# The last stage's eight gated sums as whole fp32 products: hi and lo parts of the gated factor and of the output weights removed, the weights in one transfer

## The chip, the cores and the metric

The kernel runs on all 8 cores of one Trainium2 chip. Every core runs the same program on half of one sequence, without exchange between cores. The metric is device time in microseconds of the slowest core; the time given is the median of three runs.

## The reference, cut to what matters

Two layers over x of shape (4, 1024, 256), fp32. The first is causal attention plus a linear map. The second adds three things to its input: the input itself, a feed-forward net with 4-bit weights, and a cumulative-sum attention whose gated part ends the program:

```python
    def _L1_attn_ref(x, w_qkv, w_swiglu, w_out):          # D 256, DFF 1024
        ...
        y = jax.nn.sigmoid(q) * (kv_cum / (w_cum + 1e-06))
        uv = y @ w_swiglu.T
        u, g = jnp.split(uv, 2, axis=-1)
        return x + u * jax.nn.silu(g) @ w_out.T

    def _L1_ffn_ref(x, ...):                              # width 2048
        ...
        gelu = jnp.tanh(0.7978845608028654 * (gate + 0.044715 * gate ** 3)) * gate * 0.5 + gate * 0.5
        inter = gelu * up
        out = jnp.einsum('tn,hn->th', inter, Wd)
```

## The kernel before, in words

A core owns 512 rows of tokens (CW = 512, four tiles of 128). The program has three parts: projections, first-layer attention, and `phase_b`, which holds the second layer and is the last part. `phase_b` runs 24 steps, numbered u. Steps 0 to 15 (MF = 16) are the feed-forward net: each makes 128 of its 2048 inner columns. Steps 16 to 23 (MU = 8) are the gated part of the attention: each makes 128 of its 1024 columns. In parallel with the first 16 steps, the same loop does the cumulative sums (`layer1` on TensorE, `gated_mean` on VectorE) that give y, which step 16 needs.

A step goes through these hands:

- `up_gate(u)`, TensorE: up and gate columns, 12 products of 512 columns into two PSUM banks. Each fp32 factor is split into a hi and a lo part of type fp32r, and `three` (lines 55, 56, 57) issues hi·hi, lo·hi and hi·lo.
- `gate(u)`, ScalarE (line 1512): Gelu or Silu of the gate columns into the ring `gg`, which has three slots.
- `times_up(u)`, VectorE (line 1709): times the up columns; the result is f, in the same slot.
- `sum_out(u)`, TensorE: adds f times the step's output weights into the 512x256 output in PSUM, four token tiles with f as the stationary operand and 256 columns of weights moving.

`sum_out` has two forms. For steps 0 to 15 it multiplies the fp32 f and the fp32 weights (`whole`) as they are: four matrix products (line 1664), which the trace records as eight. For steps 16 to 23 it uses `three` on hi and lo parts: 12 products of 256 columns. Those parts have to be made. `f_hi` (ScalarE, line 1520) copies f to fp32r, and `f_lo` (GpSimd, line 1464) subtracts that copy from f; for step 23 VectorE subtracts instead (line 1786). The output weights `w_out` (1024x256, 1 MB) come in two transfers of 512 KB into `raw_out` (line 1442); each half is split by `out_hi` (ScalarE, line 1524, in steps 15 and 17) and `out_lo` (GpSimd, line 1470). The second transfer reuses `raw_out`, so it waits until the first half is split. The first waits for `v_summed`, because `raw_out` is also the scratch `sqp` of the cumulative part.

The order on TensorE is written out by the loop: `up_gate(u)`, then `sum_out(u - 2)` (SUM_LAG = 2). So steps 17 to 23 of up_gate alternate with sums, and the last three sums stand one behind the other with no up_gate between them. `up_gate(u)` waits for f of step u - 2. Behind the last sum VectorE adds the residual in two halves (line 1790), each released by `rows_summed`, and SyncE sends each half out.

Of the kernel before, what the change touches and what calls it, by code (L numbers as in the profile page):

```python
# [1349 lines left out]
STEPS = MF + MU  # L1350
FRING, SPLIT_RING = 3, 2
SUM_LAG = 2
# [13 lines left out]
CUM_K_AT, CUM_V_AT, QUOT_AT, MUL_AT = EXP_AT + 1, EXP_AT + 2, EXP_AT + 3, EXP_AT + 6  # L1366
OUT_HI_AT = {15: 0, 17: 1}

ORDER = list(range(STEPS))


def split_before(u):
    return sum(step >= MF for step in ORDER[:u])

# [5 lines left out]
def phase_b(nc, w_out, packed, out, kept, early):  # L1380
    with ExitStack() as ctx:
# [8 lines left out]
        qkvh, qkvl, swh, swl, ring, xfh, xfl = (early[n] for n in ("qkvh", "qkvl", "swh", "swl", "ring", "xfh", "xfl"))  # L1390
        woh, wol = early["out_weights"]

# [7 lines left out]
        yh, yl = xh, xl  # L1400
        fh, fl = (kept["ks"][:, 0, i, :].rearrange("p (s n) -> p s n", s=SPLIT_RING) for i in range(2))
        early["down"] = sb("down", [P, DOWN_RING, NIBBLES, CW])
# [4 lines left out]
        rk, rq, rp = early["at"][:, :, :], roots[:, 0:1, :], roots[:, 1:2, :]  # L1407
        raw_out = sb("raw_out", [P, MU // 2, E])
        sqk, sqq = wc, kc
        sqp = raw_out[:, :, :].rearrange("p m e -> p (m e)").rearrange("p (k s) -> p k s", k=KE)  # L1410
        mean = sb("mean", [P, P])
# [5 lines left out]

        fixed, wout_hi, wout_lo = sem("fixed"), sem("wout_hi"), sem("wout_lo")
        wout_in = [sem(f"wout_in{i}") for i in range(2)]
        kq_ready, kq_copied, squared = sem("kq_ready"), sem("kq_copied"), sem("squared")  # L1420
# [4 lines left out]
        yh_done, yl_done = sem("yh_done"), sem("yl_done")  # L1425
        act_done, f_done, fh_done, fl_done = (sem(n) for n in ("act_done", "f_done", "fh_done", "fl_done"))
        ug_ready = early["ug_ready"]
        prefix_ready, prefix_added = sem("prefix_ready"), sem("prefix_added")
        last_fl_done, rows_summed = sem("last_fl_done"), sem("rows_summed")
        summed, residual, oo_done, oo_out = sem("summed"), sem("residual"), sem("oo_done"), sem("oo_out")  # L1430
# [3 lines left out]
        @block.sync  # L1434
        def _(sp):
            def load_out(i):

                if i == 0:
                    sp.wait_ge(v_summed, KE)
                else:  # L1440
                    sp.wait_ge(wout_lo, 1)
                sp.dma_start(raw_out[:, :, :], w_out[i * DFF // 2:(i + 1) * DFF // 2, :].rearrange("(k p) n -> p k n", p=P))\
                  .then_inc(wout_in[i], 16)

            for i in range(EARLY_LOADS, SLICES):
                load_slice(sp, early, packed, i)
            for i in range(2):
                load_out(i)
            for i in range(2):
                sp.wait_ge(oo_done, i + 1)  # L1450
                sp.dma_start(out[2 * i * P:2 * (i + 1) * P, :].rearrange("(t p) e -> p t e", p=P),
                             oo[:, 2 * i:2 * i + 2, :]).then_inc(oo_out, 16)
            sp.wait_ge(oo_out, 2 * 16)

        @block.gpsimd
        def _(pool):
# [3 lines left out]

            def f_lo(u):
                pool.wait_ge(fh_done, split_before(u) + 1)
                slot = split_before(u) % SPLIT_RING
                nc.gpsimd.tensor_tensor(fl[:, slot, :], gg[:, u % FRING, :], f32(fh[:, slot, :]), ALU.subtract)\
                  .then_inc(fl_done, 1)

            def out_lo(i):
                pool.wait_ge(wout_hi, i + 1)
                r = slice(i * MU // 2, (i + 1) * MU // 2)
                nc.gpsimd.tensor_tensor(wol[:, r, :], raw_out[:, :, :], f32(woh[:, r, :]), ALU.subtract).then_inc(wout_lo, 1)  # L1470

            attention_lo(nc, pool, early, (early["ah"],), (early["al"],), NI - 1)
            lo_of_slice(nc, pool, early, EARLY_SLICES)
            for u in range(STEPS):
                if u == Y_AT:
                    pool.wait_ge(yh_done, 1)
                    nc.gpsimd.tensor_tensor(yl[:, :, :], qq[:, :, :], f32(yh[:, :, :]), ALU.subtract).then_inc(yl_done, 1)
                if u - 1 in DEQUANT_AT:
                    lo_of_slice(nc, pool, early, DEQUANT_AT[u - 1])
                if ORDER[u] >= MF and u < STEPS - 1:  # L1480
                    f_lo(u)
                if u == 0:

                    pool.wait_ge(early["rows_scaled"], 2 * TC)
                    own = x1[:, TC * OWN:TC * OWN + TC, :].rearrange("p t (m e) -> p t m e", e=NIBBLES)
                    nc.gpsimd.tensor_tensor(own, own, xn[:, :, :, :].rearrange("p t e m -> p t m e"), ALU.add).then_inc(residual, 1)
                if u == LN_P_AT:
                    norm_scales(nc, pool, early, kept["half"], 0, 1)
                    rms_scales(nc, pool, early, kept["half"], 0, 1)
                if u in OUT_HI_AT:  # L1490
                    out_lo(OUT_HI_AT[u])

        @block.scalar
        def _(act):
# [10 lines left out]
            def gate(u):  # L1505
                act.wait_ge(ug_ready, u + 1)
                if u >= FRING:
                    if ORDER[u - FRING] < MF:
                        act.wait_ge(summed, u - FRING + 1)
                    else:  # L1510
                        act.wait_ge(fl_done, split_before(u - FRING) + 1)
                nc.scalar.activation(gg[:, u % FRING, :], ps[:, BANK_UG + 2 * (u % 2), :],  # L1512
                                     ACT.Gelu_apprx_tanh if ORDER[u] < MF else ACT.Silu).then_inc(act_done, 1)

            def f_hi(u):
                act.wait_ge(f_done, u + 1)
                k = split_before(u)
                if k >= SPLIT_RING:
                    act.wait_ge(summed, place(MF + k - SPLIT_RING) + 1)
                nc.scalar.activation(fh[:, k % SPLIT_RING, :], gg[:, u % FRING, :], ACT.Copy).then_inc(fh_done, 1)  # L1520

            def out_hi(i):
                act.wait_ge(wout_in[i], 16)
                nc.scalar.activation(woh[:, i * MU // 2:(i + 1) * MU // 2, :], raw_out[:, :, :], ACT.Copy).then_inc(wout_hi, 1)

            attention_hi(nc, act, early, (early["ah"],), NI - 1)
            for u in range(STEPS):
                if u and ORDER[u - 1] >= MF:
                    f_hi(u - 1)
                if u == Y_AT:  # L1530
# [29 lines left out]
                if u == EXP_AT + 1:  # L1560
                    act.wait_ge(exp_done, KE + 2)
                    nc.scalar.activation(qq[:, :, :], qq[:, :, :], ACT.Copy, bias=1.0).then_inc(quotient, 1)
                if u in OUT_HI_AT:
                    out_hi(OUT_HI_AT[u])
            f_hi(STEPS - 1)

        @block.tensor
        def _(pe):
# [77 lines left out]
            def sum_out(u):  # L1646
                if ORDER[u] < MF:
                    pe.wait_ge(f_done, u + 1)
                elif u < STEPS - 1:
                    pe.wait_ge(fl_done, split_before(u) + 1)  # L1650
                else:
                    pe.wait_ge(last_fl_done, 1)
                if u == 0:
# [3 lines left out]
                if step < MF:  # L1657
# [3 lines left out]
                    whole = early["down"][:, step // QUARTER % DOWN_RING, step % 2, (step // 2 % 2) * E:(step // 2 % 2) * E + E]  # L1661
                    for t in range(TC):
                        r = slice(t * P, t * P + P)
                        mm = nc.tensor.matmul(ps[:, BANK_OUT + t // 2, (t % 2) * E:(t % 2) * E + E], gg[:, u % FRING, r], whole,  # L1664
                                              start=u == 0 and t % 2 == 0, stop=False, skip_group_check=True)
                    mm.then_inc(summed, 1)
                    return
                if step in (MF, MF + MU // 2):
                    pe.wait_ge(wout_lo, 1 if step == MF else 2)
                hi, lo = woh[:, step - MF, :], wol[:, step - MF, :]  # L1670
                slot = split_before(u) % SPLIT_RING
                for t in range(TC):
                    r = slice(t * P, t * P + P)

                    mm = three(nc, ps[:, BANK_OUT + t // 2, (t % 2) * E:(t % 2) * E + E], fh[:, slot, r], fl[:, slot, r],
                               hi, lo, False, u == STEPS - 1, skip_group_check=True)
                    if u == STEPS - 1 and t % 2:
# [19 lines left out]
        def _(dve):  # L1697
# [69 lines left out]
            for u in range(STEPS):  # L1767
# [15 lines left out]

            slot = (MU - 1) % SPLIT_RING
            dve.wait_ge(fh_done, MU)
            nc.vector.tensor_tensor(fl[:, slot, :], gg[:, (STEPS - 1) % FRING, :], f32(fh[:, slot, :]), ALU.subtract)\
              .then_inc(last_fl_done, 1)
            for i in range(2):
# [103 lines left out]
```

## Time and profile before

| | |
|---|---|
| median of three runs | 354.26 us (354.25 to 354.32) |
| profiled execution, its own time | 355.02 us |
| its span, slowest core (core 4) | 353.3 us |
| spans of the eight cores | 350.9 to 353.3 us |
| mean granted TensorE clock of core 4 | 0.960 |

A span is from the first to the last instruction of a core. The profiled execution takes 1.7 us beside its span, and its time is 0.76 us over the median. PE is TensorE's matrix products and PEld its weight loads, which overlap them; DVE is VectorE, ACT ScalarE, POOL GpSimd, SP SyncE. A record of a product is longer than the distance to the next one's start, because products are pipelined: what a product costs on TensorE is read from start to start.

### The profile page before, as it was taken

The numbers are of one execution on the slowest core, as the hardware profiler recorded it, in microseconds if no ns is written. First come the engines' busy times: TensorE is split into PE (matmuls) and PEld (weight loads), VectorE is DVE, ScalarE is ACT, GpSimd is POOL, SyncE is SP. The second block draws the span as 40 slices with busy tenths as digits, with TensorE's granted clock in tenths as the row PEclk, the third lists the DMA queues.
The fourth block names the chain that finished last, engine by engine and source line by source line (L and its number), as shares of the span: only waits on it lengthen the run. The fifth ranks groups of instructions, "written<-read, shape, count | busy, mean of one in ns | idle before, by whom it ended". The sixth has DMA issues, their size and how long they took to land. (4 is left out here: it accounts for less than half of the span.)

```text
span 353.3 us, 4729 instructions; the slowest of 8 cores (350.9 to 353.3 us)
## 1 busy us (share of the span) xinstructions
PE 318.6 (90%) x1782; PEld 221.2 (63%) x1782; DVE 245.0 (69%) x335; ACT 178.4 (50%) x324; POOL 110.7 (31%) x109
## 2 busy tenths in 40 slices
PE   0878987699999999899998888799999999999995
PEld 0664766465645645445444356688877886788885
DVE  6599967778896785973549466997757899921113
ACT  2447550155577675756966452445269921253221
POOL 7044210011432502713312643338022023065330
PEclk9996999989999999989999698989999999999999
DMA  6800000500000102002210400124132220010001
GB/s 152 267 5 2 1 0 3 147 5 0 2 2 15 47 0 62 1 1 62 69 52 0 118 4 0 39 82 108 30 103 52 57 71 0 0 43 18 0 2 59
DMA packets 10510, 14.86 MB, mean 42 GB/s; under 512 B 2388, under 2 KB 5720, under 8 KB 10488
## 3 DMA queue, kind: packets, MB, share of 16 engines
q1 hardware_dynamic: 10488, 14.57, 15.2%
q8 instruction: 14, 0.23, 0.3%
q14 instruction: 8, 0.07, 0.1%
HBM read 13.97 MB, written 0.52 MB: 41 GB/s over the span
## 5 line engine op out<-in xcount | busy, mean ns | idle before, releaser
L723 DVE TENSOR_REDUCE kept_mx<-kept_ps 128x2 f32<-128x1024 f32 x64 | 62.8, 1019 | 18.5 <-PE kept_ps L708 17.1
L1162 ACT ACTIVATE t_pr<-kept_ps 128x512 f32<-128x512 f32 (+3 forms) x128 | 49.5, 438 | 46.4 <-PE kept_ps L1231 39.9
L1231 PE MATMUL kept_ps<-kept_qs,kept_ks 128*128 128x512 f32 (+3 forms) x189 | 62.2, 398 | 2.3 <-ACT t_pr L1162 1.1
L708 PE MATMUL kept_ps<-kept_ks,kept_qs 128*128 128x512 f32 (+3 forms) x192 | 55.5, 373 | 8.1 <-DVE kept_mx L723 4.8
L1126 POOL TENSOR_SCALAR_AFFINE_SELECT t_pr<-t_pr 128x512 f32<-128x512 f32 x32 | 21.8, 682 | 99.2 <-ACT t_pr L1162 99.2
L1231 PEld LDWEIGHTS kept_ps<-kept_qs,kept_ks 128*128 128x128 f32 x189 | 34.8, 198 | 25.9 <-ACT t_pr L1162 14.9
L708 PEld LDWEIGHTS kept_ps<-kept_ks,kept_qs 128*128 128x128 f32 x192 | 32.3, 194 | 28.5 <-DVE kept_mx L723 17.8
L1159 ACT ACTIVATE t_pr<-kept_ps,kept_prefix 128x512 f32<-128x512 f32 x64 | 39.3, 690 | 13.1 <-PE kept_ps L1231 12.7
L1214 PE MATMUL kept_ps<-t_pr,kept_vv 128*32 128x512 f32 (+3 forms) x384 | 43.1, 526 | 0.9 <-DVE t_ot L1296 0.9
L1709 DVE TENSOR_TENSOR b_gg<-kept_ps,b_gg 128x512 f32<-128x512 f32 x24 | 16.3, 680 | 36.2 <-ACT b_gg L1512 36.1
L723 DVE TENSOR_REDUCE kept_mm<-kept_ps 128x2 f32<-128x256 f32 (+3 forms) x32 | 25.9, 821 | 21.4 <-PE kept_ps L712 21.4
L1512 ACT ACTIVATE b_gg<-kept_ps 128x512 f32<-128x512 f32 x24 | 14.3, 595 | 35.8 <-PE kept_ps L57 35.8
L1664 PE MATMUL kept_ps<-b_down,b_gg 128*128 128x256 f32 x128 | 30.2, 379 | 0.0
L1664 PEld LDWEIGHTS kept_ps<-b_down,b_gg 128*128 128x128 f32 x128 | 24.2, 189 | 4.2 <-issue 0.5
L55 PE MATMUL kept_ps<-kept_ks,kept_qs 128*128 128x512 f32 x60 | 25.5, 424 | 1.0 <-DVE b_gg L1709 0.5
L57 PE MATMUL kept_ps<-kept_ks,kept_qs 128*128 128x512 f32 x60 | 23.5, 392 | 0.0
L56 PE MATMUL kept_ps<-kept_ks,kept_qs 128*128 128x512 f32 x60 | 23.4, 390 | 0.0
L712 PE MATMUL kept_ps<-kept_future,kept_identb 128*128 128x128 bf16 x128 | 18.7, 229 | 0.0
L935 POOL TENSOR_TENSOR kept_qs<-early_stage,kept_qs 128x1024 fp32r<-128x1024 f32 x4 | 10.9, 2724 | 23.0 <-ACT kept_qs L927 23.0
L935 POOL TENSOR_TENSOR kept_qs<-early_bits,kept_qs 128x1024 fp32r<-128x1024 f32 x3 | 7.8, 2599 | 25.3 <-ACT kept_qs L927 25.3
L1214 PEld LDWEIGHTS kept_ps<-t_pr,kept_vv 128*32 128x32 f32 x384 | 8.0, 112 | 12.1 <-issue 6.3
L55 PEld LDWEIGHTS kept_ps<-kept_ks,kept_qs 128*128 128x128 f32 x60 | 11.4, 190 | 5.4 <-DVE b_gg L1709 1.9
(224 smaller groups left out, 605.3 us busy)
## 6 DMA issues: line engine op xcount, KB each, us to landing
early_stage<-in_w_swiglu SPq DMA_DIRECT2D x4, 512.0 KB, 3.8
early_stage<-in_gu_codes SPq DMA_DIRECT2D x8, 256.0 KB, 2.6
early_stage<-in_gu_scales SPq DMA_DIRECT2D x64, 32.0 KB, 2.0
a_xb<-in_x SPq DMA_DIRECT2D x2, 512.0 KB, 8.3
early_stage<-in_dn_codes SPq DMA_DIRECT2D x4, 256.0 KB, 2.6
early_stage<-in_dn_scales SPq DMA_DIRECT2D x32, 32.0 KB, 2.0
b_raw_out<-in_w_out SPq DMA_DIRECT2D x2, 512.0 KB, 4.7
early_stage<-in_w_qkv SPq DMA_DIRECT2D x2, 384.0 KB, 6.0
```

The lines of the kernel that those rows point to most:

```text
L55: nc.tensor.matmul(out, lh, rh, start=start, stop=False, **more)
L56: nc.tensor.matmul(out, ll, rh, start=False, stop=False, **more)
L57: return nc.tensor.matmul(out, lh, rl, start=False, stop=stop, **more)
L708: mm_ = nc.tensor.matmul(scores[:, half, :], qs[:, 2 * g + pair, qt * P:qt * P + P], ks[:, half, g, k0:k0 + width], start=True, stop=not d ...
L712: mm_ = nc.tensor.matmul(scores[:, half, width - P:width], identb[:, :], future[:, :], start=False, stop=True)
L723: return nc.vector.tensor_reduce(dst, scores, AX_X, ALU.max)
L1126: nc.gpsimd.affine_select(out=d, in_=d, compare_op=ALU.is_ge, fill=0.0, base=0, pattern=[[0, G], [1, P]], channel_multiplier=-1)\
L1159: nc.scalar.activation(pr[:, k % P_SLOTS, i, off:CW], ps[:, score_bank(G * k + i), off:CW], ACT.Exp, bias=masked, scale=float(D) ** -0.5). ...
L1162: nc.scalar.activation(pr[:, k % P_SLOTS, i, off:CW], ps[:, score_bank(G * k + i), off:CW], ACT.Exp, scale=float(D) ** -0.5).then_inc(exp_ ...
L1214: mm_ = nc.tensor.matmul(ps[32 * i:32 * i + 32, BANK_O, off:CW], vv[:, g, kt, :], pr[:, k % P_SLOTS, i, off:CW], start=(j == 0), stop=(j = ...
L1231: nc.tensor.matmul(ps[:, score_bank(u), off:CW], ks[:, i % 2, g, kt * P:kt * P + P], qs[:, 2 * g + i // 2, c * CW + off:c * CW + CW], star ...
L1664: mm = nc.tensor.matmul(ps[:, BANK_OUT + t // 2, (t % 2) * E:(t % 2) * E + E], gg[:, u % FRING, r], whole, start=u == 0 and t % 2 == 0, st ...
```

## The change

For steps 16 to 23 `sum_out` takes the form that steps 0 to 15 have: fp32 f and fp32 weights, multiplied whole. `f_hi`, `f_lo`, `out_hi`, `out_lo` and the last step's split on VectorE go, with their buffers and semaphores. `w_out` is loaded by one transfer of 1 MB into a buffer of its own, `wout`, whose first half still serves as `sqp` earlier; the transfer still waits for `v_summed`.

```diff
-        raw_out = sb("raw_out", [P, MU // 2, E])
+        wout = sb("wout", [P, MU, E])
         sqk, sqq = wc, kc
-        sqp = raw_out[:, :, :].rearrange("p m e -> p (m e)").rearrange("p (k s) -> p k s", k=KE)
+        sqp = wout[:, 0:MU // 2, :].rearrange("p m e -> p (m e)").rearrange("p (k s) -> p k s", k=KE)
...
-            for i in range(2):
-                load_out(i)
+            sp.wait_ge(v_summed, KE)
+            sp.dma_start(wout[:, :, :], w_out.rearrange("(k p) n -> p k n", p=P)).then_inc(wout_in, 16)
...
                 if u >= FRING:
-                    if ORDER[u - FRING] < MF:
-                        act.wait_ge(summed, u - FRING + 1)
-                    else:
-                        act.wait_ge(fl_done, split_before(u - FRING) + 1)
+                    act.wait_ge(summed, u - FRING + 1)
...
             def sum_out(u):
-                if ORDER[u] < MF:
-                    pe.wait_ge(f_done, u + 1)
-                elif u < STEPS - 1:
-                    pe.wait_ge(fl_done, split_before(u) + 1)
-                else:
-                    pe.wait_ge(last_fl_done, 1)
+                pe.wait_ge(f_done, u + 1)
...
-                if step in (MF, MF + MU // 2):
-                    pe.wait_ge(wout_lo, 1 if step == MF else 2)
-                hi, lo = woh[:, step - MF, :], wol[:, step - MF, :]
-                slot = split_before(u) % SPLIT_RING
+                else:
+                    if step == MF:
+                        pe.wait_ge(wout_in, 16)
+                    whole = wout[:, step - MF, :]
                 for t in range(TC):
                     r = slice(t * P, t * P + P)
-                    mm = three(nc, ps[:, BANK_OUT + t // 2, (t % 2) * E:(t % 2) * E + E], fh[:, slot, r], fl[:, slot, r],
-                               hi, lo, False, u == STEPS - 1, skip_group_check=True)
+                    mm = nc.tensor.matmul(ps[:, BANK_OUT + t // 2, (t % 2) * E:(t % 2) * E + E], gg[:, u % FRING, r], whole,
+                                          start=u == 0 and t % 2 == 0, stop=u == STEPS - 1, skip_group_check=True)
...
-            slot = (MU - 1) % SPLIT_RING
-            dve.wait_ge(fh_done, MU)
-            nc.vector.tensor_tensor(fl[:, slot, :], gg[:, (STEPS - 1) % FRING, :], f32(fh[:, slot, :]), ALU.subtract)\
-              .then_inc(last_fl_done, 1)
```

On TensorE, the end of the program before: the last products of the sum of step 22 and the first of step 23 (`kept_ks` holds both the parts of f and the parts of the weights; line 55 is hi·hi).

```order
L55 MATMUL kept_ps<-kept_ks 128x256
L56 MATMUL kept_ps<-kept_ks 128x256
L57 MATMUL kept_ps<-kept_ks 128x256
L55 MATMUL kept_ps<-kept_ks 128x256 [waits b_last_fl_done]
L56 MATMUL kept_ps<-kept_ks 128x256
L57 MATMUL kept_ps<-kept_ks 128x256
```

The same place now, the last product of up_gate of step 23 and the sums of steps 21, 22 and 23 (`b_gg` is f, `b_wout` the weights):

```order
L57 MATMUL kept_ps<-early_al,early_swh 128x512
L1611 MATMUL kept_ps<-b_wout,b_gg 128x256 [waits b_f_done]
L1611 MATMUL kept_ps<-b_wout,b_gg 128x256 x3
L1611 MATMUL kept_ps<-b_wout,b_gg 128x256 [waits b_f_done]
L1611 MATMUL kept_ps<-b_wout,b_gg 128x256 x3
L1611 MATMUL kept_ps<-b_wout,b_gg 128x256 [waits b_f_done]
L1611 MATMUL kept_ps<-b_wout,b_gg 128x256 x3
L1375 UNCONDITIONAL_BRANCH
```

Twelve products a sum have become four, and each sum waits for f itself instead of its lo part.

On ScalarE, steps 16 to 19 before (`b_gg` written is the Silu, `kept_ks` from `b_gg` is `f_hi`, `kept_ks` from `b_raw_out` is `out_hi`):

```order
L1524 ACTIVATE kept_ks<-b_raw_out 128x1024 [waits b_wout_in0]
L1512 ACT_TABLE_LOAD [waits b_summed]
L1512 ACTIVATE b_gg<-kept_ps 128x512 [waits early_ug_ready]
L1520 ACTIVATE kept_ks<-b_gg 128x512 [waits b_f_done]
L1512 ACTIVATE b_gg<-kept_ps 128x512 [waits b_summed,early_ug_ready]
L1524 ACTIVATE kept_ks<-b_raw_out 128x1024 [waits b_wout_in1]
L1520 ACTIVATE kept_ks<-b_gg 128x512 [waits b_f_done]
L1512 ACTIVATE b_gg<-kept_ps 128x512 [waits b_summed,early_ug_ready]
L1520 ACTIVATE kept_ks<-b_gg 128x512 [waits b_summed,b_f_done]
L1512 ACTIVATE b_gg<-kept_ps 128x512 [waits b_fl_done,early_ug_ready]
```

ScalarE now, from step 14's Gelu to its end:

```order
L1476 ACTIVATE b_gg<-kept_ps 128x512 [waits b_summed,early_ug_ready] x2
L1476 ACT_TABLE_LOAD [waits b_summed]
L1476 ACTIVATE b_gg<-kept_ps 128x512 [waits early_ug_ready]
L1476 ACTIVATE b_gg<-kept_ps 128x512 [waits b_summed,early_ug_ready] x7
L1375 UNCONDITIONAL_BRANCH
```

Nothing but the eight Silus is left there, each behind the sum that frees its slot of `gg` and behind its own up_gate.

## Rows read from the trace of the kernel before

**Rows 1.** The page, busy time and share of the span by engine.

```profile
PE 318.6 (90%) x1782; PEld 221.2 (63%) x1782; DVE 245.0 (69%) x335; ACT 178.4 (50%) x324; POOL 110.7 (31%) x109
```

**Rows 2.** Core 4, five stretches: length, busy PE, PEld, DVE, ACT, POOL, clock, DMA share, GB/s.

```profile
228.00:240.00 12.00, 11.41 (x43) 9.35 (x44) 11.83 (x22) 5.51 (x10) 4.71 (x3) 0.86 0.32 87
281.00:303.30 22.30, 21.69 (x94) 17.09 (x92) 22.13 (x22) 6.52 (x9) 6.39 (x2) 1.00 0.12 32
303.34:324.13 20.79, 20.79 (x93) 17.44 (x93) 7.79 (x8) 7.66 (x10) 8.28 (x5) 1.00 0.08 26
324.13:344.99 20.86, 20.86 (x121) 18.44 (x120) 3.46 (x5) 6.16 (x10) 7.98 (x6) 1.00 0.00 1
344.99:349.80 4.81, 4.73 (x37) 4.31 (x35) 2.07 (x3) 1.23 (x2) 0.00 (x0) 1.00 0.00 0
```

**Rows 3.** Waits from 300 us on, TensorE's only: us, times, longest.

```profile
PEld kept_ps L55 <- DVE b_gg L1709: 0.5, 1, 0.5
PEld kept_ps L55 <- DVE kept_ks L1786: 0.3, 1, 0.3
```

**Rows 4.** Timeline of TensorE, whole sums of steps 13 and 15: start, duration of eight records.

```profile
310.69 1.89 PE L1664 MATMUL kept_ps<-b_down,b_gg 128*128 128x256 f32 x8
...
319.64 1.89 PE L1664 MATMUL kept_ps<-b_down,b_gg 128*128 128x256 f32 x8
```

**Rows 5.** The same timeline: first products of the gated sums and of the up_gates between.

```profile
324.13 0.28 PE L55 MATMUL kept_ps<-kept_ks 128*128 128x256 f32 x1
...
325.56 0.39 PE L55 MATMUL kept_ps<-early_ah,early_swh 128*128 128x512 f32 x1
...
328.30 0.28 PE L55 MATMUL kept_ps<-kept_ks 128*128 128x256 f32 x1
...
344.99 0.28 PE L55 MATMUL kept_ps<-kept_ks 128*128 128x256 f32 x1
```

**Rows 6.** Chain of what ended last: a whole sum, then the program's end.

```profile
319.80 1.73 PE kept_ps L1664 x8
...
346.69 0.64 ACT kept_ks L1520
...
347.35 0.70 DVE kept_ks L1786
...
348.10 0.39 PE kept_ps L55
...
349.12 0.69 DVE kept_vv L1790
...
349.83 0.69 DVE kept_vv L1790
```

**Rows 7.** Timeline of the last step on DVE and PE.

```profile
345.82 0.69 DVE L1709 TENSOR_TENSOR b_gg<-kept_ps,b_gg 128x512 f32<-128x512 f32 x1 [3.48 <-ACT b_gg L1512]
347.75 0.28 PE L57 MATMUL kept_ps<-kept_ks 128*128 128x256 f32 x1
...
349.51 0.28 PE L57 MATMUL kept_ps<-kept_ks 128*128 128x256 f32 x1
```

**Rows 8.** Groups by line, 302 to 354 us: removed work on ACT and POOL.

```profile
L1464 POOL TENSOR_TENSOR kept_ks<-b_gg,kept_ks 128x512 fp32r<-128x512 f32 x7 | 9.1, 1294 | 18.2 <-ACT kept_ks L1520 18.2
L1520 ACT ACTIVATE kept_ks<-b_gg 128x512 fp32r<-128x512 f32 x8 | 5.0, 630 | 6.1 <-PE kept_ps L57 5.4 <-DVE b_gg L1709 0.8
L1470 POOL TENSOR_TENSOR kept_ks<-b_raw_out,kept_ks 128x1024 fp32r<-128x1024 f32 x2 | 4.8, 2413 | 0.5 <-ACT kept_ks L1524 0.5
```

**Rows 9.** Transfers of the output weights, and VectorE's scans on the chain.

```profile
282.47 0.42 SPq L1442 DMA_DIRECT2D b_raw_out<-in_w_out  x1
b_raw_out<-in_w_out SPq DMA_DIRECT2D x1, 512.0 KB, 5.5
285.97 1.25 DVE b_wc L1704
290.37 2.46 DVE b_kc L1704 x2
```

More of the change, by code:

```diff
@@ L1350 @@
 STEPS = MF + MU
-FRING, SPLIT_RING = 3, 2
+FRING = 3
 SUM_LAG = 2
@@ L1366 @@
 CUM_K_AT, CUM_V_AT, QUOT_AT, MUL_AT = EXP_AT + 1, EXP_AT + 2, EXP_AT + 3, EXP_AT + 6
-OUT_HI_AT = {15: 0, 17: 1}
 ORDER = list(range(STEPS))
-def split_before(u):
-    return sum(step >= MF for step in ORDER[:u])
 def place(step):
@@ L1390, in phase_b @@
         qkvh, qkvl, swh, swl, ring, xfh, xfl = (early[n] for n in ("qkvh", "qkvl", "swh", "swl", "ring", "xfh", "xfl"))
-        woh, wol = early["out_weights"]
         xnr_own = kept["vv"][:, :, :, :].rearrange("p g t d -> p (g t d)").rearrange("p (t e) -> p t e", e=E)
@@ L1400, in phase_b @@
         yh, yl = xh, xl
-        fh, fl = (kept["ks"][:, 0, i, :].rearrange("p (s n) -> p s n", s=SPLIT_RING) for i in range(2))
         early["down"] = sb("down", [P, DOWN_RING, NIBBLES, CW])
@@ L1416, in phase_b @@
         BANK_UG, BANK_OUT = 2, 6
-        fixed, wout_hi, wout_lo = sem("fixed"), sem("wout_hi"), sem("wout_lo")
-        wout_in = [sem(f"wout_in{i}") for i in range(2)]
+        fixed, wout_in = sem("fixed"), sem("wout_in")
         kq_ready, kq_copied, squared = sem("kq_ready"), sem("kq_copied"), sem("squared")
@@ L1425, in phase_b @@
         yh_done, yl_done = sem("yh_done"), sem("yl_done")
-        act_done, f_done, fh_done, fl_done = (sem(n) for n in ("act_done", "f_done", "fh_done", "fl_done"))
+        act_done, f_done = sem("act_done"), sem("f_done")
         ug_ready = early["ug_ready"]
         prefix_ready, prefix_added = sem("prefix_ready"), sem("prefix_added")
-        last_fl_done, rows_summed = sem("last_fl_done"), sem("rows_summed")
+        rows_summed = sem("rows_summed")
         summed, residual, oo_done, oo_out = sem("summed"), sem("residual"), sem("oo_done"), sem("oo_out")
@@ L1435, in _ @@
         def _(sp):
-            def load_out(i):
-                if i == 0:
-                    sp.wait_ge(v_summed, KE)
-                else:
-                    sp.wait_ge(wout_lo, 1)
-                sp.dma_start(raw_out[:, :, :], w_out[i * DFF // 2:(i + 1) * DFF // 2, :].rearrange("(k p) n -> p k n", p=P))\
-                  .then_inc(wout_in[i], 16)
             for i in range(EARLY_LOADS, SLICES):
                 load_slice(sp, early, packed, i)
-            for i in range(2):
-                load_out(i)
+            sp.wait_ge(v_summed, KE)
+            sp.dma_start(wout[:, :, :], w_out.rearrange("(k p) n -> p k n", p=P)).then_inc(wout_in, 16)
             for i in range(2):
@@ L1459, in _ @@
             nc.gpsimd.memset(eps[:, :], RMS_EPS).then_inc(fixed, 1)
-            def f_lo(u):
-                pool.wait_ge(fh_done, split_before(u) + 1)
-                slot = split_before(u) % SPLIT_RING
[L1464 to L1470, printed above, removed]
             attention_lo(nc, pool, early, (early["ah"],), (early["al"],), NI - 1)
@@ L1479, in _ @@
                     lo_of_slice(nc, pool, early, DEQUANT_AT[u - 1])
-                if ORDER[u] >= MF and u < STEPS - 1:
-                    f_lo(u)
                 if u == 0:
@@ L1489, in _ @@
                     rms_scales(nc, pool, early, kept["half"], 0, 1)
-                if u in OUT_HI_AT:
-                    out_lo(OUT_HI_AT[u])
         @block.scalar
@@ L1507, in gate @@
                 if u >= FRING:
-                    if ORDER[u - FRING] < MF:
-                        act.wait_ge(summed, u - FRING + 1)
-                    else:
-                        act.wait_ge(fl_done, split_before(u - FRING) + 1)
+                    act.wait_ge(summed, u - FRING + 1)
                 nc.scalar.activation(gg[:, u % FRING, :], ps[:, BANK_UG + 2 * (u % 2), :],
                                      ACT.Gelu_apprx_tanh if ORDER[u] < MF else ACT.Silu).then_inc(act_done, 1)
[L1515 to L1524, printed above, removed]
             attention_hi(nc, act, early, (early["ah"],), NI - 1)
             for u in range(STEPS):
-                if u and ORDER[u - 1] >= MF:
-                    f_hi(u - 1)
                 if u == Y_AT:
@@ L1562, in _ @@
                     nc.scalar.activation(qq[:, :, :], qq[:, :, :], ACT.Copy, bias=1.0).then_inc(quotient, 1)
-                if u in OUT_HI_AT:
-                    out_hi(OUT_HI_AT[u])
-            f_hi(STEPS - 1)
         @block.tensor
@@ L1646, in sum_out @@
             def sum_out(u):
-                if ORDER[u] < MF:
-                    pe.wait_ge(f_done, u + 1)
-                elif u < STEPS - 1:
-                    pe.wait_ge(fl_done, split_before(u) + 1)
-                else:
-                    pe.wait_ge(last_fl_done, 1)
+                pe.wait_ge(f_done, u + 1)
                 if u == 0:
@@ L1661, in sum_out @@
                     whole = early["down"][:, step // QUARTER % DOWN_RING, step % 2, (step // 2 % 2) * E:(step // 2 % 2) * E + E]
[L1662 to L1667, printed above, removed]
-                if step in (MF, MF + MU // 2):
-                    pe.wait_ge(wout_lo, 1 if step == MF else 2)
-                hi, lo = woh[:, step - MF, :], wol[:, step - MF, :]
-                slot = split_before(u) % SPLIT_RING
+                else:
+                    if step == MF:
+                        pe.wait_ge(wout_in, 16)
+                    whole = wout[:, step - MF, :]
                 for t in range(TC):
                     r = slice(t * P, t * P + P)
-                    mm = three(nc, ps[:, BANK_OUT + t // 2, (t % 2) * E:(t % 2) * E + E], fh[:, slot, r], fl[:, slot, r],
-                               hi, lo, False, u == STEPS - 1, skip_group_check=True)
+                    mm = nc.tensor.matmul(ps[:, BANK_OUT + t // 2, (t % 2) * E:(t % 2) * E + E], gg[:, u % FRING, r], whole,
+                                          start=u == 0 and t % 2 == 0, stop=u == STEPS - 1, skip_group_check=True)
                     if u == STEPS - 1 and t % 2:
```

## The prediction

> **What bounds the kernel now.** I read the page first: TensorE is busy 318.6 us, 90% of the span, and no other engine is above 69% [rows 1]. An average over the span hides stages, so I cut the end of the program into stretches next [rows 2]. The reader is to compare TensorE's busy time with each stretch's length. From 303.34 to 324.13 us it is busy 20.79 of 20.79 us, from 324.13 to 344.99 us 20.86 of 20.86, from there to the last product 4.73 of 4.81. In the same three stretches ScalarE, VectorE and GpSimd have more than half of their time free. Then I looked for what TensorE waited for from 300 us on: two waits, 0.5 us for an f at about 303 us, before any step that the change touches, and 0.3 us for the last lo part of f, line 1786 [rows 3]. In the gated steps TensorE is therefore the bound, and the eight splits beside it run in its shadow, all but the last. The timeline [rows 4, 5] and the chain [rows 6] then give prices, from start to start.
>
> **Price of a whole sum and of a split sum.** Step 13's whole sum starts at 310.69, step 15's at 319.64, and step 16's first split product at 324.13 [rows 4, 5]. That is three periods of one up_gate and one whole sum: 13.44 / 3 = 4.480 us. The chain gives the whole sum itself 1.73 us [rows 6]. Step 16's split sum starts at 324.13 and the up_gate behind it at 325.56, so it takes 1.43 us. Five periods of one split sum and one up_gate run from 324.13 to 344.99: 20.86 / 5 = 4.172 us [rows 5]. The two periods differ by 0.308 us, the two sums by 1.73 - 1.43 = 0.30 us, so the up_gates cost the same in both. Four products made whole take longer than twelve split ones. The whole price comes from other weights (`down`), but with the same shape, types and stationary operand (f in `gg`) as the new sums have, and under full clock, 1.00, as in the gated steps [rows 2].
>
> By the Trainium skill (FP8 and Floating Point Precision, section TensorE Precision Notes) a true fp32 product takes four passes through the array. Against three split products of one pass each that would make a whole sum 4/3 of a split one, 1.91 us. The rows show 1.73, and the sum below goes by the rows.
>
> **The sum, part by part.**
>
> 1. Five periods with an up_gate in them, the sums of steps 16 to 20: 5 x 0.308 = +1.54 us on TensorE.
> 2. The last three sums. Before, they run from 344.99 to the end of the last product, 349.51 + 0.28 = 349.79 [rows 5, 7]: 4.80 us, the wait included. After, two whole sums of 1.73 us and a last one of 1.89 us (its eight records with the drain [rows 4]) make 5.35 us: +0.55 us. In this term lies the gain from the shorter hand-over: step 22's last product starts at 347.75 and step 23's first at 348.10, 0.35 us apart where their neighbours stand 0.12 apart, and the first one behind the wait is itself 0.1 us longer [rows 6, 7]. Some 0.3 us are won here, no more.
> 3. The removed splits: eight copies of 0.63 us on ScalarE, seven subtractions of 1.29 us and two of 2.41 us on GpSimd [rows 8]. They lie beside TensorE's full stretches and cost nothing now, so taking them away gains nothing. If TensorE were not full, each step would gain its copy and subtraction, 0.63 + 1.29 = 1.9 us; the last step, where VectorE subtracts, is the only place where this shows, and it is in term 2.
> 4. What is late next at the end. f of step 23 is ready 1.52 us behind the start of step 21's sum (345.82 + 0.69 = 346.51 against 344.99 [rows 5, 7]). TensorE reaches step 23 only after two whole sums, 3.46 us, so f comes 1.9 us early and no wait is left. The residual additions are released by halves of the last sum. The second half of a whole sum takes 0.87 us, longer than an addition of 0.69 us [rows 6], so the second addition follows the last product directly, as it does now (349.83 against 349.79). The tail behind it is unchanged.
> 5. Silu of step u now waits for the sum of step u - 3 instead of its lo part. That sum stands ahead of up_gate u on TensorE, so it is done 2.7 us or more before the Silu's other wait (one up_gate, 325.56 to 328.30 [rows 5]). Cost zero; behind the Silu only VectorE's product would wait.
> 6. The single transfer. It is the last load in SyncE's queue as before, so nothing but the output stores stands behind it. The first half is issued at 282.47 us and lands 5.5 us later [rows 9]. Bounds for the whole: 5.5 us if both halves run side by side, 11.0 us if one after the other, that is by 293.5 us. The first use is step 16's sum at 324.13, 30 us later. The second transfer and its wait for the split vanish; nobody waited for them. The longer transfer lies beside VectorE's scans, which are on the chain. A scan under the first half's transfer took 1.25 us, two scans after it 2.46 us, 1.23 each [rows 9]. Bounds: nothing, or 0.02 / 1.23 of up to 5.5 added microseconds, 0.1 us; I take nothing.
>
> Together 1.54 + 0.55 = +2.09 us, all of it on TensorE and at the end. Against the profiled execution that is a span of 353.3 + 2.1 = 355.4 us and a time of 355.02 + 2.1 = 357.1 us. The median stands 0.76 us below that execution's own time; I take the same difference off and predict 354.26 + 2.09 = 356.35, so 356.3 us, 0.6% slower. 0.2%, 0.7 us, is about what a measurement of this kernel can tell from no change.
>
> What no row shows is whole sums one behind the other, as the last three are. Lower bound: they cost no more than split sums, 1.43 us each, and the sum falls by 0.9 us to +1.2. Upper bound: each costs 1.89 us, as if it drained before the next, +2.4. I take 1.73, since a whole sum among other products is the nearest row.
>
> **Rivals.**
>
> - *Whole sums over `wout` are cheap and the hand-over decides: faster.* Place: the eight sums from 324.13 us. With 0.3 us won at the end, the kernel is unchanged when a whole sum costs 1.43 + 0.3 / 8 = 1.47 us, and is more than 0.2% faster below 1.38 us. At 1.3 us each: 8 x (-0.13) - 0.3 = -1.3 us, 352.9 us. For it: the weights come straight from memory instead of through VectorE's decoding, and no split work touches the buffers. Against it: 1.73 us stands in a stage where the copies and subtractions of [rows 8] lay partly beside it and partly not. Faster 0.04, unchanged 0.04.
> - *The price goes by passes.* 8 x (1.91 - 1.43) - 0.3 = +3.5 us, 357.8 us. This is the page's rule of above worked out. Against it are the three equal periods of 4.48 us. Chance 0.03.
> - *The clock falls.* The whole products might draw the granted clock down in the last 28 us. The lowest row that I show, 228 to 240 us, has 0.86 [rows 2]; at that level 28 us become 32.5, +2.1 +4.5, 360.9 us. Against it: 1.00 from 303 us on, with whole sums in 21 us of it. Chance 0.03. The Trainium skill (TensorE: Matmul & The Clock Gate, Part 1) has a limiter that takes a die to 13/16 of the clock when three of its cores run dense products. By that rule the trace disagrees: all eight cores run this stage, and the row stands at 1.00.
> - *The weights come late.* They would have to take 41 us instead of 5.5 for half. Chance 0.01, over 357.1 us with a wait of 0.8 us or more.
>
> **How the numbers follow.** The forecast has 0.85. Its range goes from 355.4 (+1.2) to 357.1 (+2.4, and 0.4 more for a part ahead that comes out differently: two executions of the kernel before, the profiled one and the median, are already 0.76 apart). The time given is that of the sum, 356.3. Outside lie the cheap sums, faster or unchanged (0.08), the passes (0.03), the clock (0.03) and the late weights (0.01), 0.15 together, so the range is the forecast's own. Slower by over 0.2%: 0.85 + 0.03 + 0.03 + 0.01 = 0.92; within 0.2%: 0.04; faster: 0.04.
>
> **What would show it right or wrong.** Right: the start of the gated sums stays near 324.1 us on core 4, or moves by what the core's earlier clock moves it; the period of a gated step is 4.48 us instead of 4.17; TensorE has no wait behind step 16; the chain has no step on ScalarE between the last up_gate and the last product; the last sum ends 27.7 us after step 16's starts, against 25.66 now. Wrong: a whole sum that is not 1.73 us, above all among the last three; a granted clock under 1.00 in the stage; idle time of TensorE at step 16's sum, released by a DMA; longer scans on VectorE between 283 and 294 us; a first gated sum more than 0.5 us later.

## The result and the profile after

The changed kernel takes 356.33 us (median of four runs, 356.07 to 356.52) against 354.25 us before (four runs, 353.52 to 354.32): a ratio of 1.006, 95% interval 1.0047 to 1.0073, or 2.1 us slower. The forecast was 356.3 us. The profiled execution takes 356.07 us with a span of 354.3 us, on core 1; of the 2.1 us it shows 1.0, and the part on why says where the rest is. In a few executions, of the kernel before and of some of the experiments, cores of one die show a mean granted clock as low as 0.81 and the time is 364 to 384 us; every ratio here leaves them out.

Four stretches of core 1 after: length, busy PE, PEld, DVE, ACT, POOL, clock, DMA share, GB/s. They answer to the last four of [rows 2].

```profile
281.00:302.40 21.40, 20.85 (x90) 16.36 (x89) 21.23 (x21) 5.67 (x8) 6.39 (x2) 1.00 0.19 56
302.40:323.25 20.85, 20.77 (x93) 17.45 (x93) 7.88 (x9) 4.62 (x6) 2.40 (x1) 1.00 0.00 1
323.25:345.65 22.40, 22.40 (x102) 18.87 (x100) 3.46 (x5) 2.98 (x5) 0.00 (x0) 1.00 0.00 1
345.65:351.00 5.35, 5.34 (x25) 4.37 (x23) 1.38 (x2) 0.60 (x1) 0.00 (x0) 1.00 0.00 0
```

TensorE is still busy for the whole of the two stretches with gated sums (22.40 of 22.40 us, 5.34 of 5.35), at a granted clock of 1.00; in them GpSimd has nothing left and ScalarE half of what it had. The five periods of sum and up_gate take 22.40 us where they took 20.86, the last three sums 5.34 where they took 4.80.

The timeline of TensorE after, the eight gated sums alone: start, duration, records.

```profile
323.25 1.89 PE L1611 MATMUL kept_ps<-b_wout,b_gg 128*128 128x256 f32 x8
327.73 1.89 PE L1611 MATMUL kept_ps<-b_wout,b_gg 128*128 128x256 f32 x8
332.21 1.89 PE L1611 MATMUL kept_ps<-b_wout,b_gg 128*128 128x256 f32 x8
...
345.65 5.34 PE L1611 MATMUL kept_ps<-b_wout,b_gg 128*128 128x256 f32 x24
```

These answer to [rows 5]. The period is 4.48 us; it was 4.17.

The waits from 300 us on, those of TensorE (PEld) and of ScalarE's line 1476, the Gelu and the Silu; they answer to [rows 3]:

```profile
ACT b_gg L1476 <- PE kept_ps L57: 29.5, 9, 3.9
ACT L1476 <- PE kept_ps L1611: 1.2, 1, 1.2
PEld kept_ps L55 <- DVE b_gg L1645: 0.5, 1, 0.5
```

The 0.3 us for the last lo part is gone, the other wait stands as before. The Silus wait for their own up_gate (line 57). The only wait for a sum is that of the table load ahead of the first Silu, 1.2 us, and the Silu behind it still starts on its up_gate. The end on VectorE, f of step 23 and the two residual additions, answers to [rows 6, 7]:

```profile
346.48 0.69 DVE L1645 TENSOR_TENSOR b_gg<-kept_ps,b_gg 128x512 f32<-128x512 f32 x1 [3.79 <-ACT b_gg L1476]
350.17 0.69 DVE L1722 TENSOR_TENSOR kept_vv<-kept_ps,kept_x 128x512 f32<-128x512 f32 x1 [3.00 <-PE kept_ps L1611]
351.03 0.69 DVE L1722 TENSOR_TENSOR kept_vv<-kept_ps,kept_x 128x512 f32<-128x512 f32 x1 [0.17 <-PE kept_ps L1611]
```

### The profile page after: what moved, and what is told of

Its sections match the earlier page's. It is cut to its first block and busy times, and to the rows that moved or that the text cites. A ratio compares the mean times of both kernels' runs of the same rounds, so it can differ in the third digit from the quotient of the medians.

```text
span 354.3 us, 4637 instructions; the slowest of 8 cores (352.0 to 354.3 us)
## 1 busy us (share of the span) xinstructions
PE 320.4 (90%) x1750; PEld 221.5 (63%) x1750; DVE 244.5 (69%) x334; ACT 171.5 (48%) x314; POOL 97.1 (27%) x100
## 5 line engine op out<-in xcount | busy, mean ns | idle before, releaser
L708 PEld LDWEIGHTS kept_ps<-kept_ks,kept_qs 128*128 128x128 f32 x192 | 32.2, 194 | 28.6 <-DVE kept_mx L723 17.9
L1611 PE MATMUL kept_ps<-b_wout,b_gg 128*128 128x256 f32 x64 | 14.8, 379 | 0.0
```

The costliest lines, as they stand in the source:

```text
L708: mm_ = nc.tensor.matmul(scores[:, half, :], qs[:, 2 * g + pair, qt * P:qt * P + P], ks[:, half, g, k0:k0 + width], start=True, stop=not d ...
```

## The experiments

The theory is that TensorE's own time decides, 0.30 us for each whole sum and 0.3 us back for the last hand-over. Each ratio below is to the kernel before, timed beside it on the same chip. Where a fraction of a microsecond matters, a length inside one trace says more than a time.

**The hand-over alone.** Step 23's sum is whole, the others are split.

```diff
+SPLIT = list(range(MF, STEPS - 1))
...
-            slot = (MU - 1) % SPLIT_RING
-            dve.wait_ge(fh_done, MU)
-            nc.vector.tensor_tensor(fl[:, slot, :], ...).then_inc(last_fl_done, 1)
```

> Only step 23's sum is whole; steps 16 to 22 stay split, weights still in two transfers. Theory (TensorE's own time decides): the short hand-over wins about 0.3 us, the whole sum costs 0.3 us; the last product ends at 347.87 + 1.89 = 349.76 instead of 349.79, so 354.2 us, no difference that can be told, although ScalarE's copy and VectorE's subtraction are gone from the end. Rival (the chain copy, subtraction, sum at the end decides): its 1.5 us come off, 352.7 us.

Measured: 0.9999, 0.9989 to 1.001. TensorE's timeline, the last split product of step 22 and the whole sum of step 23:

```profile
347.65 0.28 PE L57 MATMUL kept_ps<-kept_ks 128*128 128x256 f32 x1
347.77 1.89 PE L1670 MATMUL kept_ps<-b_raw_out,b_gg 128*128 128x256 f32 x8
```

The whole sum starts 0.12 us behind the product before it: the wait of [rows 6, 7] is gone, and with it ScalarE's and VectorE's 1.3 us of work, but the whole sum takes back what that wins. Two hands fewer at the very end gain nothing, since the sums of steps 21 and 22 had covered all but 0.3 us of them. The rival's 1.5 us lie far outside the interval.

**The splits kept.** All sums are whole, and every copy, subtraction and both transfers are still made. What the splits make is left unused.

```diff
-                elif u < STEPS - 1:
-                    pe.wait_ge(fl_done, split_before(u) + 1)
...
+                    whole = raw_out[:, step - MF, :]
```

> All eight sums whole, as in the change, but every split (copies on ScalarE, subtractions on GpSimd and VectorE, two transfers) is still made; their results are not used. Theory: the splits lie beside a full TensorE, so the time is that of the change, 356.3 us (+2.1 to before). Rival (the change also gained something by the removed work, which hid part of a larger price of the whole sums): clearly above 356.3 us, by 0.5 us or more.

Measured: 1.006, 1.0047 to 1.0073, the same ratio as the change's. The groups by line from 302 us on show the unused work standing there at the same durations as in [rows 8]:

```profile
L1464 POOL TENSOR_TENSOR kept_ks<-b_gg,kept_ks 128x512 fp32r<-128x512 f32 x7 | 9.0, 1290 | 19.3 <-ACT kept_ks L1519 19.3
L1519 ACT ACTIVATE kept_ks<-b_gg 128x512 fp32r<-128x512 f32 x8 | 5.0, 629 | 5.3 <-DVE b_gg L1696 5.3
L1470 POOL TENSOR_TENSOR kept_ks<-b_raw_out,kept_ks 128x1024 fp32r<-128x1024 f32 x2 | 4.8, 2390 | 0.5 <-ACT kept_ks L1523 0.5
L1523 ACT ACTIVATE kept_ks<-b_raw_out 128x1024 fp32r<-128x1024 f32 x2 | 2.1, 1048 | 0.0
```

TensorE's timeline of the same kernel, the first gated sum and the last three:

```profile
323.37 1.89 PE L1662 MATMUL kept_ps<-b_raw_out,b_gg 128*128 128x256 f32 x8
...
345.77 5.34 PE L1662 MATMUL kept_ps<-b_raw_out,b_gg 128*128 128x256 f32 x24
```

From the first gated sum to the last product it is 345.77 + 5.34 - 323.37 = 27.74 us, to the hundredth what it is in the changed kernel. So 21 us of work on the two engines (5.0 + 2.1 + 9.0 + 4.8) were worth nothing in this stage.

**A fourth split product.** lo·lo, a term that the split leaves out, is added to each split sum, which then has sixteen products. The Trainium skill (FP8 and Floating Point Precision, section TensorE Precision Notes) counts four passes for a true fp32 product, these same four.

```diff
+                    three(nc, o, fh[:, slot, r], fl[:, slot, r], hi, lo, False, False, skip_group_check=True)
+                    mm = nc.tensor.matmul(o, fl[:, slot, r], lo, start=False, stop=u == STEPS - 1, skip_group_check=True)
```

> The split sums with the fourth product, lo x lo, too: sixteen products of 256 columns a sum instead of twelve. Theory (a split product costs the 0.12 us between two starts, whatever the number of passes): 8 x 4 x 0.12 = +3.8 us, less 0.3 us for the last wait that then lies under the longer sums: 357.8 us, above the whole sums' 356.3. Rival (price by passes alone, four passes cost the same either way): as the change, 356.3 us.

Measured: 357.76 us, 1.0096, 1.0082 to 1.0109. The timeline of TensorE, the first sum's first products and its fourth:

```profile
323.55 0.28 PE L55 MATMUL kept_ps<-kept_ks 128*128 128x256 f32 x1
323.67 0.28 PE L56 MATMUL kept_ps<-kept_ks 128*128 128x256 f32 x1
323.79 0.28 PE L57 MATMUL kept_ps<-kept_ks 128*128 128x256 f32 x1
323.91 0.28 PE L1677 MATMUL kept_ps<-kept_ks 128*128 128x256 f32 x1
```

Starts stand 0.12 us apart, so sixteen cost 1.91 us; four whole products take 1.73. Four split products are dearer than one whole product. By the Trainium skill's count of passes, with each pass priced as a split product, both would cost 1.91 us, an estimate. The traces agree with its direction, twelve split products below four whole ones, and not with that price. Spread over sixteen passes, the 1.73 us are 0.108 us a pass, another estimate, against 0.119 for a split product; why a split product takes more is not shown.

**The transfer alone.** Split sums and splits as before, weights by one transfer of 1 MB.

```diff
+            sp.wait_ge(v_summed, KE)
+            sp.dma_start(raw_out[:, :, :], w_out.rearrange("(k p) n -> p k n", p=P)).then_inc(wout_in[0], 16)
```

> Before with only the transfer changed: the output weights by one transfer of 1 MB into a buffer of their own, split sums and splits as before. Theory: nothing waits for the second transfer and nothing is slowed by the longer one: 354.25 us, no difference that can be told. Rival (the longer transfer slows VectorE's scans between 283 and 294 us): up to 1 us slower, 355.2 us, with later gated sums.

Measured: 1.0002, 0.9992 to 1.0012. The issue of the transfer, its size and the time to landing:

```profile
b_raw_out<-in_w_out SPq DMA_DIRECT2D x1, 1024.0 KB, 6.8
```

VectorE's scans of the same kernel:

```profile
281.73 4.58 DVE L1695 TENSOR_TENSOR_SCAN b_wc<-b_one,b_carry,b_kk 128x512 f32<-128x512 f32 x2
289.47 2.45 DVE L1695 TENSOR_TENSOR_SCAN b_kc<-b_one,b_carry,b_vo 128x512 f32<-128x512 f32 x2
```

In the kernel before, the timeline of VectorE has the first pair so:

```profile
282.64 4.58 DVE L1704 TENSOR_TENSOR_SCAN b_wc<-b_one,b_carry,b_kk 128x512 f32<-128x512 f32 x2
```

The pairs take 4.58 and 2.45 us, 4.58 and 2.46 [rows 9] before: the scans are as long as they were, and the transfer is nowhere near its first use. [Rows 9] has only the second scan of the first pair, 1.25 us. The first starts 0.17 us behind the issue of the transfer and takes the other 3.3 us; the prediction read past it. Why it is so long is not shown, but the size of the transfer does not change it.

**Half the sums each.** `SPLIT` holds the split steps. First steps 16 to 19 whole:

```diff
+SPLIT = list(range(MF + MU // 2, STEPS))
```

> Steps 16 to 19 whole, steps 20 to 23 split, the second half of the weights split only. Theory (every whole sum adds its own 0.3 us): 4 x 0.308 = +1.2 us, 355.5 us. Rival (the loss sits at one place of the stage, such as the three sums at the end or the change-over): either nothing or the full 2.1 us.

Measured: 1.0028, 1.0017 to 1.0039, +1.0 us. Then steps 20 to 23 whole:

```diff
+SPLIT = list(range(MF, MF + MU // 2))
```

> Steps 16 to 19 split, steps 20 to 23 whole. Theory: 0.31 us for step 20 and +0.55 us for the last three with the hand-over's gain in it, +0.9 us, 355.1 us; together with the other half +2.1. Rival (a loss at one place): nothing or the full 2.1 us.

Measured: 1.0019, 1.0008 to 1.003, +0.7 us. Both intervals hold what was expected. The traces are sharper. In the first kernel the first gated sum and the last product stand at:

```profile
323.61 1.89 PE L1668 MATMUL kept_ps<-b_raw_out,b_gg 128*128 128x256 f32 x8
...
350.23 0.28 PE L57 MATMUL kept_ps<-kept_ks 128*128 128x256 f32 x1
```

That is 350.51 - 323.61 = 26.90 us, 1.24 more than the 25.66 before (349.79 - 324.13 [rows 5, 7]). In the second kernel:

```profile
322.68 0.28 PE L55 MATMUL kept_ps<-kept_ks 128*128 128x256 f32 x1
...
343.84 5.34 PE L1670 MATMUL kept_ps<-b_raw_out,b_gg 128*128 128x256 f32 x24
```

349.18 - 322.68 = 26.50 us, 0.84 more. Together 2.08 us: the loss is spread over both halves, as TensorE's own time has it, and sits at no one place.

**The other direction.** If a split sum is 0.3 us cheaper where TensorE is full and the others have time, steps 12 to 15 should be split too. Their slice of weights goes as hi and lo parts into a free slot of the up_gate ring.

```diff
+SPLIT = list(range(12, STEPS))
...
+        downh, downl = ring[0]
...
+                nc.gpsimd.tensor_tensor(downl[:, :, :], early["bits"][1].bitcast(F32), f32(downh[:, :, :]), ALU.subtract).then_inc(down_lo, 1)
...
+                    hi, lo = (d[:, step % 2, c:c + E] for d in (downh, downl))
```

> The other direction: before, with the sums of steps 12 to 15 split too (their weights' last slice is made as hi and lo parts, f of these steps is split like that of 16 to 23). Theory (TensorE is full there too and a split sum is 0.3 us cheaper): 4 x 0.305 = -1.2 us, less some 0.2 us that TensorE then waits for the lo part of y at step 16, ready at 311.98 now: 353.2 us. Rival (GpSimd's five added subtractions between 302 and 315 us hold up VectorE's reciprocals and with them y, or come late for step 12's sum): 354.3 us or more, with waits of TensorE at step 16's products.

Measured: 0.9996, 0.9984 to 1.0008, no gain that can be told. TensorE's timeline, the first products of the sums of steps 12, 13 and 14, and between the last two step 16's first product, with its wait:

```profile
305.59 0.28 PE L55 MATMUL kept_ps<-kept_qs,kept_ks 128*128 128x256 f32 x1
...
309.77 0.28 PE L55 MATMUL kept_ps<-kept_qs,kept_ks 128*128 128x256 f32 x1
...
311.73 0.47 PE L55 MATMUL kept_ps<-early_ah,early_swh 128*128 128x512 f32 x1 [0.37 <-POOL early_al L1485]
...
314.56 0.28 PE L55 MATMUL kept_ps<-kept_qs,kept_ks 128*128 128x256 f32 x1
```

The first of the two periods takes 4.18 us, the second 4.79: half of the gain of four cheaper sums went into a wait for the lo part of y. The wait was foreseen, at 0.2 us; it cost 0.6. (The view counts its 0.37 us from the end of the record before; by starts, step 16's first product comes 0.53 us late, and it is itself 0.08 us longer.) The other half is in the trace. VectorE's first residual addition of this kernel, and TensorE's sum of step 12 in the kernel before:

```profile
347.90 1.41 DVE L1815 TENSOR_TENSOR kept_vv<-kept_ps,kept_x 128x512 f32<-128x512 f32 x2 [1.07 <-PE kept_ps L57]
```

```profile
306.21 1.89 PE L1664 MATMUL kept_ps<-b_down,b_gg 128*128 128x256 f32 x8
```

From step 12's first product to the first residual addition it takes 42.31 us (305.59 to 347.90) where it took 42.91 (306.21 to 349.12 [rows 6]). The times show less than these 0.6 us, 0.14, with 0.6 at the edge of the interval; why is open.

**Steps 14 and 15 only.** Their f is split behind y's lo part.

```diff
+SPLIT = list(range(14, STEPS))
```

> As the kernel with steps 12 to 15 split, but only steps 14 and 15, whose f is split behind the lo part of y; the slice's weights are split as there, at about 302 us. Theory: 2 x 0.305 = -0.6 us, 353.6 us. Rival (the added subtractions delay y): 354.3 us or more.

Measured: 0.9987, 0.9978 to 0.9996, 0.5 us faster. The timelines of TensorE, step 12's sum, still whole, and of VectorE, the residual additions:

```profile
305.93 1.89 PE L1679 MATMUL kept_ps<-early_bits,b_gg 128*128 128x256 f32 x8
```

```profile
348.22 1.41 DVE L1815 TENSOR_TENSOR kept_vv<-kept_ps,kept_x 128x512 f32<-128x512 f32 x2 [1.07 <-PE kept_ps L57]
```

That is 42.29 us where it was 42.91, twice 0.31: two split sums win here what four won in the kernel with the wait.

**y earlier.** The kernel split from step 12, with y's lo part on VectorE.

```diff
-                    pool.wait_ge(yh_done, 1)
-                    nc.gpsimd.tensor_tensor(yl[:, :, :], qq[:, :, :], f32(yh[:, :, :]), ALU.subtract).then_inc(yl_done, 1)
...
+                    dve.wait_ge(yh_done, 1)
+                    nc.vector.tensor_tensor(yl[:, :, :], qq[:, :, :], f32(yh[:, :, :]), ALU.subtract).then_inc(yl_done, 1)
```

> As the kernel with steps 12 to 15 split, but the lo part of y is made by VectorE (1.2 us) instead of GpSimd (2.4 us). Theory: in the kernel without this TensorE waited 0.37 us for GpSimd's lo part of y at step 16 and gained only 0.6 us from step 12's sum to the end (42.31 us in place of 42.91); with y earlier it gains the full 4 x 0.305 = 1.2 us, 353.0 us, and has no wait there. Rival (VectorE's product of step 14 then comes 0.7 us later and TensorE waits for that instead): no better than 353.6 us.

Measured: 352.95 us, 0.9966, 0.9955 to 0.9978: faster than both kernels. VectorE's timeline, y's lo part, step 14's product and the residual additions:

```profile
308.98 1.23 DVE L1787 TENSOR_TENSOR early_al<-b_qq,early_ah 128x1024 fp32r<-128x1024 f32 x1 [1.13 <-ACT early_ah L1539]
310.12 0.68 DVE L1731 TENSOR_TENSOR b_gg<-kept_ps,b_gg 128x512 f32<-128x512 f32 x1
...
347.17 1.41 DVE L1814 TENSOR_TENSOR kept_vv<-kept_ps,kept_x 128x512 f32<-128x512 f32 x2 [1.07 <-PE kept_ps L57]
```

TensorE's timeline, step 12's first product and the first one of step 16:

```profile
305.49 0.28 PE L55 MATMUL kept_ps<-kept_qs,kept_ks 128*128 128x256 f32 x1
...
311.10 0.39 PE L55 MATMUL kept_ps<-early_ah,early_swh 128*128 128x512 f32 x1
```

Step 16 starts without a wait, and from step 12's sum to the first addition it is 41.68 us: 1.23 less than before, four times 0.31.

**y alone.** That edit made to the kernel before.

> Before with only the lo part of y moved from GpSimd to VectorE, all sums as before. Theory: step 16's first product stands behind step 13's whole sum, TensorE is full there and nothing is won or lost: 354.25 us, no difference that can be told. Rival (y's lo part is late by itself): faster by 0.3 us or more.

Measured: 1.0004, 0.9992 to 1.0015. The same edit is worth nothing while TensorE reaches step 16 later than y does, and 0.6 us once the sums ahead of it are shorter (42.31 to 41.68, the two kernels split from step 12).

## Why the prediction was right, and where it was not

*What bounds the stage: right.* Work taken from ScalarE and GpSimd gained nothing, work put on them gained where it shortened TensorE's sums, and the traces shown have TensorE full through the gated sums.

*The price of a sum: right.* Five periods of 4.480 us were forecast and 22.40 / 5 = 4.48 measured. The price came from a sum over other weights, and held. One reading of it needs care: the 1.73 us of a whole sum are the chain's figure, while the 1.43 of a split sum stood from start to start. In the timeline before, the up_gate behind step 15's whole sum begins so:

```profile
321.18 0.58 PE L55 MATMUL kept_ps<-early_ah,early_swh 128*128 128x512 f32 x1
```

It starts 1.54 us behind the sum's start (319.64 [rows 4]), and its first product is recorded 0.19 us longer than the 0.39 of others. From start to start the up_gates do not cost the same in both, then, as the prediction has it; what the sum rests on, the difference of whole periods, holds either way.

*The last three sums: right.* 5.35 us forecast, 5.34 measured. What no row had shown, whole sums one behind the other, cost as much as among other products. From the first gated sum to the last product it is 27.74 us (323.25 to 350.99); 27.7 was forecast. It is 27.74 us on each of the eight cores, and 25.66 to 25.68 before. That the median met the forecast to 0.03 us is partly luck: the four executions lie 0.45 us apart.

*The hand-over: right.* 0.3 us, alone and inside the change. f of step 23 is ready at 347.17, and TensorE comes to step 23 at 345.65 + 2 x 1.73 = 349.11, the 1.9 us early that were forecast; the second addition starts 0.04 us behind the last product.

*The Silu's new wait and the transfer: right at no cost.* After, the 1 MB landed in 6.5 us on core 1 and in 6.3 to 8.5 us over the eight cores, between the bounds of 5.5 and 11.0.

*The profiled execution: wrong by 1 us.* The step that failed is the one that laid the whole sum on the profiled span, 355.4 us, and time, 357.1 us. They came out at 354.3 and 356.07. The sum itself is there, 27.74 against 25.66 us. But the profile takes the slowest core, now core 1, and its first gated sum starts at 323.25 where core 4's stood at 324.13 [rows 5]; behind the second addition's start there are 3.3 us instead of 3.5. 2.08 - 0.88 - 0.2 gives the 1.0 us seen. The prediction took it that the slowest core comes to the first gated sum when it did before. But that moment differs by more than the whole effect between cores that run the same program at once. The earliest core of the trace before is core 5, of the trace after core 0; TensorE's timelines have their first gated sums at:

```profile
321.81 0.28 PE L55 MATMUL kept_ps<-kept_ks 128*128 128x256 f32 x1
```

```profile
320.94 1.89 PE L1611 MATMUL kept_ps<-b_wout,b_gg 128*128 128x256 f32 x8
```

The cores lie between 321.81 and 324.13 us before and between 320.94 and 323.25 after. Before, the latest, core 4, has the lowest mean granted clock, 0.960, and the earliest the highest, 0.975; the order between them does not follow the clock strictly, and no run shows the cause. The medians, over several executions, moved by the 2.1 us that the sum gave.

*The rivals.* Cheap whole sums over `wout`: 1.73 us, no. By passes: the sixteen split products cost that price, the whole ones do not. A falling clock: 1.00 through all four stretches. Late weights: no wait of TensorE at step 16.

## What to carry to other kernels

Where one engine is full, price an edit by what it does to that engine's own starts, and count the others' work as nothing, however much of it goes; here removing 21 us of it did not pay for 0.3 us a sum. Read the price from the same shape elsewhere in the same trace, over a whole period from start to start, rather than from a count of passes. And before the bound engine is given less work, look for what arrives just in time for it: the same edit to y was worth nothing until the sums ahead of it became shorter.

## What was not expected of the hardware

A transfer of twice the size took longer, but on most cores not twice as long: over the eight cores of the kernel before, the first 512 KB took 3.9 to 6.1 us (5.5 on core 4 [rows 9]) and the second 3.8 to 4.3; 1 MB took 6.3 to 8.5 us in the changed kernel and in the one with the transfer alone.

VectorE's product of y took longer in the kernels in which GpSimd subtracts beside it. VectorE's timeline, in the kernel before:

```profile
307.17 1.23 DVE L1763 TENSOR_TENSOR b_qq<-b_kc,b_qq 128x1024 f32<-128x1024 f32 x1
```

and in the kernel split from step 12 with y on VectorE, with GpSimd's timeline under it:

```profile
306.43 1.43 DVE L1785 TENSOR_TENSOR b_qq<-b_kc,b_qq 128x1024 f32<-128x1024 f32 x1
```

```profile
305.48 1.29 POOL L1468 TENSOR_TENSOR kept_ks<-b_gg,kept_ks 128x512 fp32r<-128x512 f32 x1 [0.28 <-ACT kept_ks L1527]
```

GpSimd's subtraction ends at 306.77, 0.34 us into the product, and the product is 0.20 us longer. The product takes 1.42 or 1.43 us on every core of both kernels split from step 12, and 1.22 or 1.23 on every core of the kernel before, of the one split from step 14 and of the one with y alone, where no subtraction lies beside it. That fits, but no run takes the subtraction away alone.
